# Transposing h by VectorE squares and a trip through DRAM, in place of TensorE transposes

### What is the reference?

```python
h = jnp.maximum(_layernorm(x, axis=-1), 0.0)
mask = (adj > 0).astype(x.dtype)
deg = jnp.sum(mask, axis=1, keepdims=True)
agg = mask @ h / jnp.maximum(deg, 1.0)
self_f = h @ W_self + b_self
nb_f = agg @ W_nb + b_nb
combined = jnp.concatenate([self_f, nb_f], axis=-1)
out = combined @ W_comb + b_comb
x = x + jax.nn.relu(out)
```

### What does the change do?

From group 3 on h is not transposed by TensorE. VectorE transposes each 32 x 32 square of the group's h in one instruction, SyncE stores the result to a DRAM tensor, and four DMA loads read it back in 512-byte pieces into h_t. The host orders the rows of x differently for these groups. Z and S of these groups each keep two PSUM banks of their own. The orders on SyncE, ScalarE, VectorE and TensorE in the early groups are changed as well. The functions `turn_quarters` (SyncE) and `turn_squares` (VectorE) are new.

```diff
--- before.py
+++ after.py
@@ -38,6 +38,7 @@
 LAST = (3, 11, 19, 27, 31)
 UNITS = 32
 LAG = 3
+TURNED = 3
 CONVERSIONS = ((), (0,), (1,), (2,), (3, 4), (5, 6), (7,), (8, 9))
 SUMS = {2: 0, 4: 1, 5: 2}
 RAWS = 4
@@ -59,6 +60,7 @@
     KC = D // P
 
     rd_dram = nc.dram_tensor("rd_dram", (BLOCKS, 2 * COLS), F32, kind="Internal").ap()
+    h_dram = nc.dram_tensor("h_dram", (GROUPS, P, 1024), F32, kind="Internal").ap()
 
     with ExitStack() as ctx:
         def sb(name, shape, dt):
@@ -80,6 +82,7 @@
         counts_pair = sb("counts_pair", [P, 2, COLS], F16)
         w_all = sb("w_all", [P, 2, KC, D], F32)
         moments = sb("moments", [P, GROUPS, 4, 6], F32)
+        squares = sb("squares", [P, 1024], F32)
         mean_sum = sb("mean_sum", [P, 4], F32)
         mean_gap = sb("mean_gap", [P, 4], F32)
         mean_neg = sb("mean_neg", [P, 4], F32)
@@ -151,8 +154,13 @@
         def turn_bank(n):
             return bank[4 + n % 4]
 
+        def z_bank(g, side):
+            return turn_bank(6 * g + 2 + side) if g < TURNED else turn_bank(side)
+
         def s_bank(g, half):
-            return bank[half] if g == 0 else turn_bank(6 * g + 6 + half)
+            if g == 0:
+                return bank[half]
+            return turn_bank(6 * g + 6 + half) if g < TURNED else turn_bank(2 + half)
 
         def product_out(b, p):
             if b == 0:
@@ -207,6 +215,9 @@
         h_ready = sem("h_ready")
         ht_in_psum = sem("ht_in_psum")
         ht_ready = sem("ht_ready")
+        squares_ready = sem("squares_ready")
+        squares_stored = sem("squares_stored")
+        ht_landed = sem("ht_landed")
         z_in_psum = sem("z_in_psum")
         z_ready = sem("z_ready")
         s_in_psum = sem("s_in_psum")
@@ -268,7 +279,30 @@
             load_x(6)
             load_raw(3)
             load_x(7)
-            for step in range(RAWS, 2 * UNITS):
+            def turn_quarters(g):
+                n = g - TURNED + 1
+                sp.wait_ge(squares_ready, n)
+                sp.dma_start(h_dram[g], squares[:, :]).then_inc(squares_stored, 16)
+                sp.wait_ge(squares_stored, 16 * n)
+                sp.wait_ge(s_in_psum, 2 * (g - 2) + 2)
+                blocks = h_dram[g].rearrange("(q j) (c f n) -> f j c q n", q=4, c=KC, f=4)
+                for f in range(4):
+                    sp.dma_start(h_t[f * 32:(f + 1) * 32, g % 2, :, :].rearrange("j c (q n) -> j c q n", q=4),
+                                 blocks[f]).then_inc(ht_landed, 16)
+
+            turn_quarters(3)
+            load_raw(4)
+            load_raw(5)
+            turn_quarters(4)
+            load_raw(6)
+            turn_quarters(5)
+            load_raw(7)
+            load_raw(8)
+            turn_quarters(6)
+            load_raw(9)
+            load_raw(10)
+            turn_quarters(7)
+            for step in range(11, 2 * UNITS):
                 load_raw(step)
             for b in (BLOCKS - 2, BLOCKS - 1):
                 for k, (side, half) in enumerate(QUARTERS):
@@ -365,7 +399,7 @@
                     if g >= 2 and side == 0:
                         act.wait_ge(low_ready, g - 1)
                     nc.scalar.copy(parts[:, g % 2, o:o + 2, :, :],
-                                   turn_bank(6 * g + 2 + side)[:, :].rearrange("p (s h n) -> p h s n", s=2, h=2)
+                                   z_bank(g, side)[:, :].rearrange("p (s h n) -> p h s n", s=2, h=2)
                                    ).then_inc(z_ready, 1)
 
             def take_high(g):
@@ -398,19 +432,21 @@
             act.wait_ge(steep_ready, 1)
             nc.scalar.activation(bias[:, 0:1], steep_bias[:], ACT.Sigmoid)
             act.wait_ge(wn_folded, 1)
+            nc.scalar.activation(abs_wn.rearrange("p c n -> p (c n)"), ps_wn[:, :], ACT.Abs).then_inc(abs_ready, 1)
             nc.scalar.copy(wn_first.rearrange("p c n -> p (c n)"), ps_wn[:, :]).then_inc(wn_first_ready, 1)
-            nc.scalar.activation(abs_wn.rearrange("p c n -> p (c n)"), ps_wn[:, :], ACT.Abs).then_inc(abs_ready, 1)
             normalise(0)
             act.wait_ge(ws_folded, 1)
             nc.scalar.copy(ws.rearrange("p c n -> p (c n)"), ps_ws[:, :]).then_inc(ws_ready, 1)
             normalise(1)
             act.wait_ge(cols_ready, 2)
             take_s(0, 0)
+            take_s(0, 1)
             normalise(2)
-            take_s(0, 1)
+            take_z(1)
             take_high(0)
             for g in range(1, GROUPS):
-                take_z(g)
+                if g > 1:
+                    take_z(g)
                 if g + 2 < GROUPS:
                     normalise(g + 2)
                 take_high(g)
@@ -473,6 +509,13 @@
                     dve.wait_ge(ht_in_psum, 2 * g + c + 1)
                     nc.vector.tensor_copy(h_t[:, g % 2, c, :], turn_bank(6 * g - 2 + c)[:, :]).then_inc(ht_ready, 1)
 
+            def turn_squares(g):
+                dve.wait_ge(h_ready, 4 * g + 4)
+                if g > TURNED:
+                    dve.wait_ge(squares_stored, 16 * (g - TURNED))
+                nc.vector.transpose(squares[:, :].rearrange("p (f t j) -> p f t j", f=8, t=4),
+                                    xs[:, g, :].rearrange("p (t f j) -> p f t j", t=4, f=8)).then_inc(squares_ready, 1)
+
             def take_ht_first(side):
                 dve.wait_ge(ht_in_psum, side + 1)
                 nc.vector.tensor_copy(h_t[:, 0, :, side * D:(side + 1) * D].rearrange("p c (q n) -> p c q n", q=2),
@@ -600,8 +643,6 @@
             take_moments(0)
             normaliser(0)
             take_moments(1)
-            take_ht_first(0)
-            take_ht_first(1)
             dve.wait_ge(colsum_ready, 1)
             nc.vector.tensor_scalar(share_left, ps_colsum[:, 0:P], 1.0 / LIMIT, TINY,
                                     ALU.mult, ALU.max).then_inc(left_ready, 1)
@@ -614,6 +655,9 @@
             dve.wait_ge(unscale_ready, 1)
             nc.vector.tensor_scalar(rescale.bitcast(I32), unscale.bitcast(I32), -1.0, float(INVERSE),
                                     ALU.mult, ALU.add).then_inc(rescale_ready, 1)
+            take_ht_first(0)
+            take_ht_first(1)
+            take_moments(2)
             dve.wait_ge(rescale_ready, 1)
             take_z_first(0)
             for half in range(2):
@@ -623,7 +667,6 @@
                                                    ps_wn[:, c * D + half * P:c * D + (half + 1) * P], rescale, ALU.mult)
             last.then_inc(wn_ready, 1)
             take_z_first(1)
-            take_moments(2)
             b_side(0)
             dve.wait_ge(cols_summed, 1)
             nc.vector.tensor_tensor(bias[:], ps_cols[:, 0:2], b_comb_cols, ALU.add).then_inc(cols_ready, 1)
@@ -631,12 +674,17 @@
             take_ht(1)
             take_moments(3)
             take_moments(4)
+            take_ht(2)
+            b_side(1)
             take_low(0)
-            for g in range(1, GROUPS):
+            turn_squares(3)
+            take_moments(5)
+            take_low(1)
+            for g in range(2, GROUPS):
                 b_side(g)
-                if g + 1 < GROUPS:
-                    take_ht(g + 1)
-                else:
+                if g + 2 < GROUPS:
+                    turn_squares(g + 2)
+                if g + 1 == GROUPS:
                     a_side(3)
                 if g + 4 < GROUPS:
                     take_moments(g + 4)
@@ -715,18 +763,27 @@
             def make_z(g):
                 w = wn_first if g == 0 else wn
                 for side in range(2):
-                    pe.wait_ge(ht_ready, side + 1 if g == 0 else 2 * g + 2)
+                    if g < TURNED:
+                        pe.wait_ge(ht_ready, side + 1 if g == 0 else 2 * g + 2)
+                    else:
+                        pe.wait_ge(ht_landed, 64 * (g - TURNED + 1))
+                    if g == TURNED:
+                        pe.wait_ge(s_ready, 2 * (g - 2) + side + 1)
+                    elif g > TURNED:
+                        pe.wait_ge(z_ready, 2 * (g - 1) + side + 1)
                     for s in range(2):
                         q = 2 * side + s
                         for c in range(KC):
-                            last = nc.tensor.matmul(turn_bank(6 * g + 2 + side)[:, s * D:(s + 1) * D],
+                            last = nc.tensor.matmul(z_bank(g, side)[:, s * D:(s + 1) * D],
                                                     h_t[:, g % 2, c, q * P:(q + 1) * P], w[:, c, :],
                                                     start=(c == 0), stop=(c == KC - 1))
                     last.then_inc(z_in_psum, 1)
 
             def make_s(g, half):
-                if g > 0:
+                if 0 < g < TURNED:
                     pe.wait_ge(z_ready, 2 * g + half + 1)
+                elif g >= TURNED:
+                    pe.wait_ge(s_ready, 2 * (g - 1) + half + 1)
                 for c in range(KC):
                     last = nc.tensor.matmul(s_bank(g, half)[:, :], ws[:, c, half * P:(half + 1) * P],
```

(15 more changed lines are left out.)

### What does the profiler show before the change?

The page is one execution under the profiler, slowest core; times in us unless marked ns, Lnnn a source line. Parts: engine busy times, 40 slices in busy tenths (PEclk is TensorE's granted clock), DMA queues, the critical chain, the costliest instruction groups (busy, mean ns, idle before and its releaser), DMA issues.

```text
span 285.8 us, 4012 instructions
## 1 busy us (share of the span) xinstructions
PE 271.4 (95%) x1496; PEld 164.2 (57%) x1496; DVE 231.1 (81%) x407; ACT 177.6 (62%) x148; POOL 62.3 (22%) x163
## 2 busy tenths in 40 slices
PE   8798789999999999999999999999999999999980
PEld 7675457867866884444444444444444444478860
DVE  3684878869773879679969889997979998899896
ACT  2535697898873866576658655665855666565100
POOL 2557888881000211001011000002000000200000
PEclk9999999999999999999999999999999999999996
DMA  7995043037354299999999999999999999992122
GB/s 266 424 419 217 0 144 125 33 141 289 104 196 147 96 345 325 412 420 419 412 404 357 414 421 400 401 381 406 384 414 414 386 407 384 404 391 107 39 77 73
DMA packets 14404, 82.86 MB, mean 290 GB/s; under 512 B 1776, under 2 KB 2288, under 8 KB 6192
## 3 DMA queue, kind: packets, MB, share of 16 engines
q1 hardware_dynamic: 11808, 73.93, 66.5%
q0 software_dynamic: 2576, 8.67, 7.8%
HBM read 78.38 MB, written 4.21 MB: 289 GB/s over the span
## 4 chain that ended last, share of the span: by engine, by line
PE 85%; DVE 5%; POOL 4%; ACT 3%; issue 2%; DVEq 0%
PE bank L776 57%; PE bank L755 9%; PE bank L722 7%; PE bank L731 7%; PE bank L806 2%; PE bank L686 1%; PE bank L711 1%; POOL newton_b L305 1%; POOL guess L298 1%; DVE w_all L582 1%; ACT mask L388 1%; DVE w_all L585 1%; ACT xs L358 1%; PE bank L799 1%; ACT ops L373 1%
## 5 line engine op out<-in xcount | busy, mean ns | idle before, releaser
L776 PE MATMUL bank<-mask,ops 128*128 128x512 f16 (+1 forms) x896 | 170.5, 352 | 0.0
L388 ACT ACTIVATE mask<-raw,steep_bias 128x2048 f16<-128x2048 int32 x64 | 125.4, 1997 | 45.5 <-PE bank L776 36.9
L776 PEld LDWEIGHTS bank<-mask,ops 128*128 128x128 f16 x896 | 87.4, 98 | 81.7 <-issue 0.6
L509 DVE TENSOR_TENSOR mask<-mask 128x1024 f16<-128x1024 f16 x32 | 22.0, 687 | 14.3 <-ACT mask L388 14.3
L731 PE MATMUL bank<-h_t,w_all 128*128 128x512 f32 x64 | 29.2, 597 | 2.5 <-ACT parts L367 2.5
L722 PE MATMUL bank<-w_all,h_t 128*128 128x256 f32 x112 | 25.4, 380 | 0.6 <-DVE h_t L474 0.6
L755 PE MATMUL bank<-mask,ops 128*128 128x256 f16 x224 | 25.4, 273 | 0.0
L349 POOL DMA_DIRECT2D out<-parts x12 | 6.6, 548 | 85.6 <-DVE parts L595 85.6
L755 PEld LDWEIGHTS bank<-mask,ops 128*128 128x128 f16 x224 | 21.8, 98 | 5.3 <-issue 2.9
L358 ACT ACTIVATE xs<-xs,shift,rstd 128x256 f32<-128x256 f32 x32 | 16.6, 591 | 12.0 <-POOL shift L313 11.5
L722 PEld LDWEIGHTS bank<-w_all,h_t 128*128 128x128 f32 x112 | 20.9, 190 | 4.9 <-DVE h_t L474 2.0
(11 more groups left out here) (110 smaller groups left out, 207.0 us busy)
## 6 DMA issues: line engine op xcount, KB each, us to landing
raw<-adj_t SPq DMA_DIRECT2D x64, 1024.0 KB, 8.1
xs<-x_nat SPq DMA_DIRECT2D x8, 512.0 KB, 9.4
parts<-x_t POOLq DMA_DIRECT2D x3, 1024.0 KB, 7.8
out<-parts POOLq DMA_DIRECT2D x8, 256.0 KB, 6.9
h_t<-rd_dram POOLq DMA_DIRECT2D x3, 512.0 KB, 8.5
out<-parts SPq DMA_DIRECT2D x4, 256.0 KB, 2.1
mask<-w_own SPq DMA_DIRECT2D x1, 515.0 KB, 5.4
mask<-w_near SPq DMA_DIRECT2D x1, 512.0 KB, 4.2
```

Source lines behind the costliest of these rows:

```text
L388: nc.scalar.activation(mask[:, u % RING, A11:A22 + 1, s * COLS:(s + 1) * COLS], raw[:, step % RAWS, :].rearrange("p (q n) -> p q n", q=4), ...
L509: nc.vector.tensor_tensor(m[:, S1], m[:, A21], m[:, A22], ALU.add).then_inc(s1_ready, 1)
L776: last = nc.tensor.matmul(product_out(b, p), ops[:, o, t, part, :], mask[:, u % RING, slot, left:left + WIDTHS[b]], start=(t == 0 and part ...
```

### What were the times without the change?

| what | before |
|---|---|
| median of 3 runs | 288.27 us (287.66 to 290.26) |
| the profiled execution: time, span | 287.58 us, 285.8 us |
| TensorE matmul busy | 271.4 us, 95% |
| VectorE busy | 231.1 us, 81% |
| ScalarE busy | 177.6 us, 62% |
| GpSimd busy | 62.3 us, 22% |
| DMA moved | 82.86 MB, mean 290 GB/s |
| TensorE's share of the chain that ended last | 85% |

### What did the forecast say?

The prediction took TensorE to bound the stretch where the change acts, its chain of waits repeating every 10.82 us from group 3 on. Sum: 288.27 - 3.5 - 1.9 + 2.2 = 285.1, rounded to 285.0 us, range 281.5 to 289.5.

### Did it help?

The kernel now needs 3.1% more time.

The changed kernel takes 298.18 us (median of 4 runs, 297.44 to 298.85); the kernel before took 289.26 us beside it (median of 4 runs). The ratio is 1.0311, with a 95% interval of 1.0244 to 1.0378: slower, by about 9 us. Ratios compare fast runs alone: one of the four runs with the trips first (288.88 us) was 2.4% longer than the fastest of them and is not in its ratio.

A forecast was written before the change was run, and what follows sets the result against it.

The forecast's parts named there:

- The transposes taken out: Groups 4 to 7 on TensorE's chain: without four sets of transposes of 0.87 us, the period falls to 9.95 us; 3.5 us less.
- The early start: Before group 3: GpSimd's statistics start 2 to 3 us earlier, returning half of TensorE's 3.8 us idle time; 1.9 us less.
- One trip by itself: h^T through DRAM, groups 3 to 7: store plus load take about 8.4 us, the load in 512-byte pieces perhaps longer.
- the way to the slower side that I thought the strongest: Small pieces double the load, five groups wait 2.5 us each: about 295 us; chance of slower by over 1%: 0.20.
- The new waiting: TensorE waiting for h^T from group 3 on: group 3 has least lead, groups 5 to 7 marginal; 2.2 us added in all.

### Why was the prediction wrong?

The main cause of the outcome: each trip of h^T through DRAM (the store of the squares and the four loads that read it back) from group 4 on stands on SyncE's queue behind adjacency loads and behind SyncE's waits for the conversions that free their buffers, and TensorE waits for it. Moving these trips ahead of the loads that stood directly before them, and nothing else, took the kernel from 1.0311 to 0.9816 of the time before (298.18 us and 282.83 us).

**The transposes taken out, 3.5 us: right.** With the trip left out (280.27 us, a ratio of 0.973), groups 4 to 7 follow each other every 9.95 us, to the hundredth the forecast period (10.82 less 0.87). From Z of group 3 to the second block that run took 59.44 us (97.71 - 38.27) where the kernel before took 62.70 (105.54 - 42.84), 3.3 us less.

**The early start, 1.9 us: right in kind, too small.** Group 2's moments went from 17.08 to 13.77 us, GpSimd's last step for group 3 from 31.79 to 28.04, and Z of group 3 from 42.84 to 40.00, 2.84 us earlier in spite of its trip; with the trip left out 4.6 us earlier. Of the 3.76 us of idle time between 20 and 40 us, half was to come back, but 3.05 us stayed. Z of group 1 began 0.68 us earlier, from it to Z of group 2 took 3.43 us less, and from there to Z of group 3 took 1.27 us more, since S of group 2 now waits 2.32 us for ScalarE's copy of Z and Z of group 3 waits 0.73 us for its trip.

**One trip by itself, about 8.4 us: right in sum, partly by luck.** Group 3's took 8.2 us, from the end of the squares at 31.84 us to Z at 40.00: 2.6 for the store, 2.65 for SyncE to issue four loads, 2.8 for a load to land, and the gaps between. The forecast had 4.2 us each for the store and the load. The store took less, the four loads together 5.5 us from the first issue to Z, as their issue one after another was not in the sum, and the two errors cancel. The pieces of 512 bytes did no harm, so the way to the slower side that I thought the strongest (loads twice as long by small pieces, every group waiting 2.5 us, 295 us) came near the measured time by another mechanism: 128 KB in such pieces landed in 2.8 us, and the long waits were those of two groups.

**The new waiting, 2.2 us in all: this step failed.** The prediction named that SyncE makes the trip in order with the adjacency loads, and that these wait for conversions, and then charged next to nothing for it: it took the trip at its length on an empty queue, and saw the least lead at group 3, which waited only 0.73 us. TensorE waited 6.06 us before Z of group 4 and 6.07 us before Z of group 6, and those Z took 5.11 and 6.53 us in place of 3.62, as they ran partly at 1.2 GHz (granted clock 0.71 and 0.56 in the stretches from 56.2 and 84.1 us, after 6 us of an idle TensorE), a cost for which the forecast had no term. That is 12.1 + 4.4 = 16.5 us. The second output block starts 11.1 us later: 16.5 less 2.84 for the early start, and less the remainder of about 2.6 us by which the time from Z of group 3 to that block is otherwise shorter.

The wait of group 4 can be taken apart from the trace. Squares done at 41.05 us; 3.75 us until SyncE gets past the adjacency load that waits for a conversion; 6.8 us for the store, where an empty queue gave 2.6; 4.6 us for the loads, until 56.22. TensorE had been ready since 50.20. The Trainium skill, "DMA: Bandwidth & Descriptors", section "Queues, rings and completion order", says that each DMA engine takes the descriptors of one ring in order and that a semaphore increment lands only after every earlier write of that engine. This trace agrees: the store of each of groups 4 to 7 landed 1.2 to 1.7 us after the 1 MB load issued just before it. The same 512 KB needed 2.6 us with nothing ahead and 6.8 to 9.3 us with loads ahead, and in a kernel with those loads cut to an eighth 3.4 us in the median.

Both halves of the cause count. With every wait of SyncE as it was and only the loads among the trips cut to 128 KB, the kernel took 288.67 us (1.0027 of before), so the bytes ahead were worth about 8 us of the some 14 us between 1.0311 and 0.9816. The rest, about 6 us, I put down to the hold: SyncE stands at a load until ScalarE has converted. In the trace of that kernel TensorE still waited 2.29, 1.08 and 1.69 us before Z of groups 4, 6 and 7, and SyncE issued their stores 3.75, 5.64 and 5.61 us after the squares were done, so the hold covers each of these waits. They add up to 5.1 us; with the trips first one wait of 1.33 us is left. So that both count is shown; how many us belong to each is an estimate. A run that kept the hold and moved the loads behind each trip (293.37 us) didn't isolate it, since those loads then stood ahead of the next store.

TensorE's matmuls waited long at every second group, but no trip was early: h^T of groups 5 and 7 landed at 67.78 and 97.09 us, where their Z began at 67.83 and 97.14. A late Z delays the one after it, and so gives the next trip more time; that the waits alternate for this reason is argued, not shown. There is also one buffer of squares, so VectorE could not write group 5's and 7's before the last store had landed (it waited 2.25 and 5.28 us). With the trips first, that wait is gone as well. Two buffers were not tried, nor the trips issued by another engine than SyncE.

### What carries over to other kernels?

A transfer that an engine waits for must be costed at its place in its queue: add the bytes issued shortly before it, and add the time for which the issuing engine stands at a wait that belongs to another transfer. Put trips that an engine is about to wait for ahead of bulk prefetches that can be late (here the kernel gained 5%, though the first such load went out at 45.61 us in place of 37.16), and remember that a prefetch put behind one trip can stand ahead of the next. A long wait of TensorE can cost a slow restart on top; here that was 4.4 us beside 12.1 us of waiting.

### What did the runs show of the hardware?

The lower clock doesn't follow from the length of a pause alone. TensorE was idle for 2.32 us before S of group 2 in the changed kernel and in all four variants of it that were run; in the changed kernel and in the one without a trip S then took 3.70 us at a granted clock of 1.00, in the other three (the trips first, the trips first with SyncE's waits kept, the loads among the trips cut to an eighth) 5.40 us at 0.68. The four waits of 4.2 to 6.1 us before a Z, two in the changed kernel and two with the waits kept, were each followed by a slow Z (5.11 to 6.53 us in place of 3.62). The Trainium skill, "TensorE: Matmul & The Clock Gate", section "What's actually happening", says that the throttled state is the default and activity releases it; the traces agree in so far as the clock returned to 1.00 in the work that followed each slow Z.

A transposition in squares of 128 x 1024 f32 took VectorE 1.24 us, no more than the two copies out of PSUM that it replaced (682 ns each). SyncE needed 0.6 us to issue each 128 KB load in 512-byte pieces, and 0.33 to 0.43 us for the 512 KB store, so issuing the four loads took about as long (2.5 us) as the store on an empty queue (2.6 us).
